# Two thirds of a value product moved ahead of the second unit's fourth bin in a hyperbolic attention layer

**Profiler page.** The page is one execution under the profiler, slowest core; times in us unless marked ns, Lnnn a source line. Parts: engine busy times, 40 slices in busy tenths (PEclk is TensorE's granted clock), DMA queues, the critical chain, the costliest instruction groups (busy, mean ns, idle before and its releaser), DMA issues.

```text
span 735.0 us, 10691 instructions
## 1 busy us (share of the span) xinstructions
PE 606.8 (83%) x3529; PEld 347.7 (47%) x3529; DVE 632.5 (86%) x1144; ACT 623.7 (85%) x507; POOL 116.0 (16%) x78
## 2 busy tenths in 40 slices
PE   4747557888989889887988888888897989869996
PEld 2423124453636454544445454545363636456574
DVE  6889999979998998989898989898989898975162
ACT  2448598998999998989899999999999999996441
POOL 4033015211110111112111211120103020311000
PEclk9975657887989887989779887989798979899999
DMA  4024220101010100000000000000000000000000
GB/s 118 0 40 105 84 54 6 30 1 29 2 30 1 28 2 17 12 16 12 14 14 14 14 14 14 14 14 14 14 14 14 0 1 1 0 1 1 1 29 30
DMA packets 13563, 15.11 MB, mean 21 GB/s; under 512 B 2400, under 2 KB 7904, under 8 KB 13536
## 3 DMA queue, kind: packets, MB, share of 16 engines
q1 hardware_dynamic: 12496, 14.18, 7.2%
q10 hardware_dynamic: 1040, 0.58, 0.4%
HBM read 9.50 MB, written 4.19 MB: 19 GB/s over the span
## 4 chain that ended last, share of the span: by engine, by line
PE 42%; ACT 21%; issue 17%; DVE 15%; another core or an unknown queue 1%; DMA 1%; SPq 1%; DVEq 1%; ACTq 0%
PE PS L997 14%; ACT X L482 8%; PE PS L1005 6%; DVE Z L731 6%; PE PS L1021 5%; PE PS L980 5%; ACT Z L483 4%; DVE Z L744 4%; ACT PT L492 4%; ACT Z L472 2%; PE PS L1032 2%; PE PS L983 2%; PE PS L1063 2%; PE PS L1074 1%
## 5 line engine op out<-in xcount | busy, mean ns | idle before, releaser
L731 DVE TENSOR_SCALAR_CACHE_REDUCE Z<-PS 128x512 f32<-128x512 f32 (+3 forms) x384 | 193.0, 554 | 33.0 <-PE PS L980 20.3
L997 PE MATMUL PS<-ident,Z 128*128 128x128 f32 x1152 | 188.4, 290 | 35.5 <-ACT PT L492 34.8
L492 ACT ACTIVATE PT<-PS 128x512 f32<-128x512 f32 x288 | 163.3, 602 | 34.3 <-PE PS L1005 24.3
L740 DVE TENSOR_TENSOR Z<-Z,X 128x4616 f32<-128x4616 f32 x32 | 178.7, 5589 | 0.0
L997 PEld LDWEIGHTS PS<-ident,Z 128*128 128x128 f32 x1152 | 146.9, 151 | 60.6 <-ACT PT L492 39.5
L744 DVE TENSOR_TENSOR Z<-Z 128x4616 f32<-128x4616 f32 x32 | 160.2, 5006 | 1.1 <-ACT Z L472 1.1
L980 PE MATMUL PS<-Ks,Qs 64*128 64x512 bf16 (+3 forms) x384 | 135.5, 396 | 30.0 <-DVE Z L731 22.4
L1021 PE MATMUL PS<-PT,Vg 128*18 128x512 f32 (+7 forms) x768 | 125.7, 678 | 26.9 <-DVE yS L751 26.9
L343 POOL TENSOR_TENSOR Dg<-nident,Z 128x1024 bf16<-128x1024 f32 x32 | 65.3, 2042 | 483.0 <-DVE Z L744 483.0
L472 ACT ACTIVATE Z<-Z 128x4616 f32<-128x4616 f32 x32 | 129.7, 4057 | 0.0
L482 ACT ACTIVATE X<-Z 128x4616 f32<-128x4616 f32 (+1 forms) x32 | 127.1, 3973 | 2.6 <-DVE Z L735 2.4
(11 more groups left out here) (145 smaller groups left out, 363.5 us busy)
## 6 DMA issues: line engine op xcount, KB each, us to landing
Qs<-qk_parts SPq DMA_DIRECT2D x56, 48.0 KB
Ks<-qk_parts SPq DMA_DIRECT2D x56, 48.0 KB
qk_parts<-Z SPq DMA_DIRECT2D x6, 256.0 KB, 4.0
qk_parts<-PT SPq DMA_DIRECT2D x6, 256.0 KB, 3.2
xres<-in_L_attn_x SPq DMA_DIRECT2D x4, 256.0 KB, 5.6
out<-X SPq DMA_DIRECT2D x4, 256.0 KB, 2.4
Qs<-qk_parts SPq DMA_DIRECT2D x28, 32.0 KB
Ks<-qk_parts SPq DMA_DIRECT2D x28, 32.0 KB
```

The costliest lines, as they stand in the source:

```text
L492: nc.scalar.activation(PT[:, u % 2, k, :], PS[:, T0 + k % NTB, :], ACT.Exp, scale=-SIGMA).then_inc(p_ready, 1)
L731: nc.vector.tensor_scalar(Z[:, u, own:own + w], PS[:, Z0 + i % NZB, 0:w], ONE_EPS, None, ALU.max, ALU.min, accum_out=Z[:, u, col:col + 1]) ...
L740: nc.vector.tensor_tensor(Z[:, u, 0:FB], Z[:, u, 0:FB], X[:, u % 2, :], ALU.add).then_inc(sum_ready, 1)
L997: mm(PS[:, bank, o:o + P], Z[:, u, OFF[t] + jt * P:OFF[t] + (jt + 1) * P], ident[:], is_transpose=True, start=(o == 0), stop=True, skip_gr ...
```

**Timings so far.**

| | before |
|---|---|
| time, median of 3 runs | 737.16 us (734.08 to 740.54) |
| profiled execution, own time | 736.81 us |
| its span in the profile | 735.0 us |
| PE busy | 606.8 us (83%) |
| DVE busy | 632.5 us (86%) |
| ACT busy | 623.7 us (85%) |
| granted TensorE clock, mean | 0.85 of full speed |

**Computes.**

```python
tq, sq = _expmap0_split(q)
tk, sk = _expmap0_split(k)
neg_inner = jnp.einsum('bhie,bhje->bhij', tq, tk) - jnp.einsum('bhid,bhjd->bhij', sq, sk)
dist = jnp.arccosh(jnp.maximum(neg_inner, 1.0 + 1e-07))
scores = -dist ** 2 / np.sqrt(D)
scores = jnp.where(causal[None, None], scores, -jnp.inf)
attn = jax.nn.softmax(scores, axis=-1) * spike_mask
y = jnp.einsum('bhij,bhjd->bhid', attn, v)
```

**Change tried.** Of the 12 matmuls in `VALUES`, the first 8 (c = 1, output columns 512 to 1023) of the first unit of a pair are issued in the step that makes its exponentials, between bin 2 and bin 3 of the second unit; the last 4 stay where all 12 stood. The second unit's value product is where it was. `values` takes its waits before its first part, and its signal `pv_done` is raised after its last.

```diff
+AHEAD = 8
...
-            def values(g, u):
-
-                if u == 0:
-                    pe.wait_ge(v_ready, g + 1)
-                pe.wait_ge(p_ready, (unit(g, u) + 1) * NB)
-                if not (isinstance(g, int) and unit(g, u) == 0):
-                    pe.wait_ge(o_saved, unit(g, u))
-                for i, (c, jt) in enumerate(VALUES):
+            def values(g, u, lo=0, hi=len(VALUES)):
+
+                if lo == 0:
+                    if u == 0:
+                        pe.wait_ge(v_ready, g + 1)
+                    pe.wait_ge(p_ready, (unit(g, u) + 1) * NB)
+                    if not (isinstance(g, int) and unit(g, u) == 0):
+                        pe.wait_ge(o_saved, unit(g, u))
+                for i, (c, jt) in list(enumerate(VALUES))[lo:hi]:
...
-                last.then_inc(pv_done, 1)
+                if hi == len(VALUES):
+                    last.then_inc(pv_done, 1)
...
                 for k in range(NTB):
                     transposed(G - 1, 2, k)
-                values(G - 1, 0)
+                values(G - 1, 0, AHEAD)
...
                 if not first:
-                    values(*prev2(g, h)[0])
+                    values(*prev2(g, h)[0], AHEAD)
                     values(*prev2(g, h)[1])
                     summed(*prev2(g, h)[0])
...
                     if not begin and i in BIN_AFTER:
                         transposed(*prev(g, h)[1], BIN_AFTER.index(i))
                 if not begin:
+                    values(*prev(g, h)[0], 0, AHEAD)
                     for k in range(len(BIN_AFTER), NB):
                         transposed(*prev(g, h)[1], k)
```

**Predicted.** The prediction took ACT as the tight engine, with no work removed. About 0.5 us in one kind of step and 0.8 in the other made 1.3 us a pair, 9 us over seven pairs: 746 us, between 735 and 757.

**After the run.** The edit cost 1.3% of the run time.

The changed kernel takes 748.06 us (median of 4 runs, 743.08 to 749.51) against 738.85 us (median of 4, one run more than in the table above, 734.08 to 742.73) for the kernel before: 1.0129 times as long, with a 95% interval of 1.0089 to 1.0169. Its profiled span is 744.3 us, against 735.0 us.

What follows compares the result with a forecast made beforehand.

Steps and rivals of the forecast that it cites:

- The main cause: In front of the bins ACT waits for: the moved matmuls, about 1.8 us at full clock, 3 us at the low one.
- That the old place gives nothing back: At the old place: removal frees nothing, as DVE saves the product only after its squaring, at 449.27; second product starts unchanged.
- About 0.5 us in the kind of step in which PE had idled ahead of the fourth bin: Second unit's fourth bin, one kind of step: PE idled 1.27 us there, so about 0.5 us of the insertion shows.
- 1.8 us less the absorbed 1.04 us, about 0.8 us net, in the other kind: Steps without PE idling: fourth bin 1.8 us later, the following 1.04 us stall absorbs part, some 0.8 us stays.
- 37.2 us from one table load to the next: ACT's step in the loop: about 37.2 us, with ACT idling only 0.55 us and 1.04 us, both times for PE.
- the 9 us: Whole loop: a loss of 1.3 us a pair of steps, 9 us over seven pairs.
- about 3 us for the eight matmuls at the low clock: Two thirds of a value product: about 3 us at the low clock (of 4.48), against 1.8 at the full one.
- That the second product may stay at the low clock, at no cost where ScalarE is late anyway: Second product, after longer PE idling: low clock may add a few us, or nothing where ACT is late; not taken whole.
- The way to a faster kernel: Scores skip waiting for DVE's clamps, full clock through second product, 1.04 us stalls vanish: about 730 us; over 1% faster, chance 0.13.

**Why the prediction was right, and which of its terms were not.**

The forecast was 746 us, between 735 and 757; measured were 748.06 us, 1.29% more than before (0.89 to 1.69%). Direction, size and main cause held; the way in which the sum comes together did not.

**The main cause.** The eight matmuls stand ahead of transposes that ScalarE waits for, in PE's fixed order, and ScalarE is the engine with the least slack: over 13 steps of the kernel before it idled 20.0 us, VectorE 39.2 and PE 61.4. (A step is the turn of about 37 us in which two units pass; a bin is one group of transposes, nine for each unit.) In 13 steps ScalarE's stalls went from 13.5 to 22.3 us, and all of the growth is at the second unit's bins (8.7 to 22.0 us), the fourth above all. Inserting the eight matmuls there while leaving all twelve in the old place gave 744.74 us, 1.1% over the kernel before (0.4 to 1.8%), with 19.1 us of stalls, in most steps the same to a few hundredths of a us (1.34 and 3.91 us against 1.34 and 3.89 at the longest). With matmuls on constants filling PE's idle time in both kernels, so that the clock was low about as long in the one as in the other (105 and 117 us), the change still cost: 742.03 against 735.73 us, and 37.1 to 37.7 us against 36.6 for a step with no bin at the low clock.

**That the old place gives nothing back: right.** DVE saves the first product only behind its squaring, so what PE does ahead of that save was not waited for (in the kernel before the product ended at 447.9 us and the save began at 449.27). After the change PE idles 4.7 to 6.0 us there instead of 1.5 to 2.8, and the second product starts no sooner for it: 11.5 to 11.8 us behind ScalarE's table load, with eight of the twelve matmuls gone from the old place as with all twelve put back.

**About 0.5 us in the kind of step in which PE had idled ahead of the fourth bin: right.** Where PE used to wait 1.27 us for ScalarE, ScalarE now waits 0.46 to 0.53 us for PE.

**1.8 us less the absorbed 1.04 us, about 0.8 us net, in the other kind: mis-sized, and the wrong way in the regular steps.** The prediction added 1.8 us to the 0.55 us that ScalarE already waited. It then waits 1.04 us, not 2.35, when the clock is full. The 0.55 us stood behind two slow bins (1.06 and 1.03 us for their four transposes, against 0.60 at the full clock), and in nine of 13 steps after the change no bin is slow; in the kernel before it was five. The stall of 1.04 us at the next first bin was absorbed as said. So a regular pair of steps, one of each kind without slow bins after the change, which was to grow by 1.3 us, shrank from 75.1 to 74.75 us (for instance 549.92 to 624.98 us before, 523.00 to 597.75 us after). The prediction's 37.2 us from one table load to the next holds for one of the two kinds alone; the other took 38.0 with the 1.04 us stall in it.

**What brought the 9 us instead: steps with the low clock in front of the fourth bin, which the sum did not hold.** The prediction named about 3 us for the eight matmuls at the low clock, but its sum took 1.8 us throughout. In the four steps with slow bins they took 1.89, 1.89, 3.21 and 2.57 us, behind bins and scores that were late themselves, and ScalarE waited 2.10, 2.72, 4.53 and 3.89 us at the fourth bin. In the fourth of the 13 steps, with three slow bins before and after, the stalls at the second unit's bins went from 1.81 to 3.76 us with the eight matmuls at 1.89: nothing of them was absorbed there (the step grew by only 0.9 us, as a stall of 0.99 us at its first unit's bins vanished). Three of these steps take 40.8 to 42.0 us; steps with as many slow bins took 38.2 to 39.9 before. Against the mean step of before, nine steps are 4.8 us shorter together and four 12.6 us longer, which makes 7.8 us over 13 steps. That the sum of the forecast came near is luck: the term left out is about as large as the one that was too high.

**That the second product may stay at the low clock, at no cost where ScalarE is late anyway: right, and worth more than it sounds.** It takes 4.2 to 5.3 us in all 14 places up to 650 us, behind 4.7 to 6.0 us of idle time, where eight of 14 took 2.73 before. The Trainium skill ("TensorE: Matmul & The Clock Gate", section HAM oscillation) describes a kernel in which each group of matmuls starts at the low clock behind a wait for a DMA. The 14 places agree, though PE waits for DVE's save here; shorter idle time goes both ways, as the product behind 2.06 us (at 258.7 us in the kernel before) took 4.43 us and the one behind 2.80 us (at 335.2 us) took 2.73. It cost the changed kernel nothing, as ScalarE's stalls at the first unit's bins went from 4.8 to 0.3 us. With the eight matmuls left out altogether it probably did cost (argued from that trace, not tested by itself): ScalarE is on time then, waits 11.5 us at the first unit's bins, and the kernel takes 754.18 us, 2.4% more than before, with less work. The two damages don't add: emptying the old place costs 2.4% alone, the insertion 1.1% alone, both together 1.3%, which fits a ScalarE that is late at one bin and finds the next ready.

**The way to a faster kernel** (the scores, coming later, no longer wait for DVE's clamps, the clock stays full through the second product, and the 1.04 us stalls vanish) happened in part. PE's idle time ahead of scores, for DVE, fell from 16.2 to 9.7 us in the 13 steps, the 1.04 us stalls vanished, and fewer steps have slow bins. The second product did not keep the full clock, and the steps with slow bins outweighed the rest.

**What stays open:** why the clock is low in front of the fourth bin in these steps and not in others. With four matmuls moved instead of eight it was low there in 12 of 13 steps (755.37 us, 2.5% more than before), with eight in four. So the time of such a change cannot be foretold from the moved work alone. No run held the clock full in front of that bin.

**What to carry to other kernels.**

Moving work on an engine that runs in a fixed order frees nothing unless something waited for the end of the old place, and it charges everything that stands behind the new one: look for what another engine waits for there, and price the moved work at both clocks if the rows nearby show both. More idle time is not always harmless: taking PE work out made this kernel slower. Where the clock swings, compare steps at the same clock, since the number of slow steps moves with every edit and hides what the edit costs; filling the idle time of both kernels alike is a cheap way to do so.

**What the runs showed of the hardware.**

- Less work, slower kernel: with eight matmuls of every pair left out the clock was low for about 222 us instead of 157 between 130 and 640 us, and the time rose by 2.4%.
- The granted clock also fell where PE had hardly been idle. In the kernel before, it fell at about 402.5 us, behind gaps of 1.27 us (at 394.87) and 0.23 us in transposes and scores, and was low for 7 us; no idle time of PE longer than 2.8 us stands in that kernel's loop, and yet the clock was low for 157 of 510 us.
- Filler in PE's idle time took the low time from 171 to 105 us in the changed kernel. The second product there still ran at the low clock in nine of 14 places (4.43 us at 413.73 us, behind 3.70 us of idle time that was left). In the kernel before, where the filler left 1.6 us or less, it took 2.73 or 2.74 us in all 14 (at 406.88 us behind 0.43 us).
- The low time does not follow the amount of moved work: 220 us with four matmuls moved, 171 with eight.
